# Spreading a transformer's inverse softmax totals on TensorE by matmuls whose weights are columns read with a step of zero

### Which function is being tuned?

```python
q = (x1 @ Wq).reshape(B, N, H, hd).transpose(0, 2, 1, 3)      # B=128, N=128, H=4, hd=32
k = (x1 @ Wk).reshape(B, N, H, hd).transpose(0, 2, 1, 3)
v = (x1 @ Wv).reshape(B, N, H, hd).transpose(0, 2, 1, 3)
scores = jnp.einsum('bhnd,bhmd->bhnm', q, k) / np.sqrt(hd)
scores = jnp.where(adjacency[None, None] > 0, scores, -1000000000.0)
attn = jax.nn.softmax(scores, axis=-1)
o = jnp.einsum('bhnm,bhmd->bhnd', attn, v)
o = o.transpose(0, 2, 1, 3).reshape(B, N, D)
o = o @ Wo + bo
x2 = _layernorm(x1 + o, g2, be2)
```

### Which lines change?

TensorE builds the spread and turned inverses itself. For each tile and head, one matmul has the 128 x 1 column of `inv` as its weights, read with a step of zero as 128 x 32, and the identity as its moving data; it writes 32 partitions of the bank. GpSimd's spread, its buffer and its semaphore are gone; TensorE waits for the reciprocals, and VectorE's next reciprocals wait for the turn. Beside this, the semaphore that a setup step of VectorE raises is another one (`rows_ready` for `row_step`), and the counts that GpSimd and TensorE wait for there are changed to suit.

```diff
 GPSIMD = """
...
-    m_skip:0 m_skip:1 t_rstd1:0 t_rstd0:1 t_rstd1:1 t_rstd0:2 t_spread_inv:0 t_rstd0:3 t_rstd1:2 t_rstd2:0
-    t_spread_inv:1 t_rstd1:3 t_rstd2:1 t_spread_inv:2 t_rstd2:2 t_spread_inv:3 m_skip:2 m_skip:3 m_skip:4 m_skip:5
+    m_skip:0 m_skip:1 t_rstd1:0 t_rstd0:1 t_rstd1:1 t_rstd0:2 t_rstd0:3 t_rstd1:2 t_rstd2:0
+    t_rstd1:3 t_rstd2:1 t_rstd2:2 m_skip:2 m_skip:3 m_skip:4 m_skip:5
...
         nc.gpsimd.tensor_tensor(t["brow"][:, 3, :], t["brow"][:, 3, :], t["brow"][:, 0, :], ALU.add).then_inc(s["row_step"], 1)
-        pool.wait_ge(s["row_step"], 2)
+        pool.wait_ge(s["row_step"], 1)
...
         pe.wait_ge(s["gat_loaded"], 16)
-        pe.wait_ge(s["row_step"], 1)
+        pe.wait_ge(s["rows_ready"], 2)
...
-        x.then_inc(s["row_step"], 1)
+        x.then_inc(s["rows_ready"], 1)
...
     def turn_inverse(g):
-        pe.wait_ge(s["inv_spread"], g + 1)
+        pe.wait_ge(s["inv_ready"], g + 1)
         pe.wait_ge(s["pT_copied"], g * HEADS + 3)
         for k in range(GROUP):
-            x = nc.tensor.transpose(b_invT[:, k, :], T["inv_wide"][:, k, :], t["ident"][:, :])
+            for h in range(HEADS):
+                rows = slice(h * HD, (h + 1) * HD)
+                x = nc.tensor.matmul(b_invT[rows, k, :], T["inv"][:, h, k:k + 1].broadcast_to([P, HD]), t["ident"][:, :],
+                                     start=True, stop=True)
         x.then_inc(s["inv_turned"], 1)
...
     def invert(g):
         dve.wait_ge(s["probs_ready"], (g + 1) * HEADS)
-        after(dve, s["inv_spread"], g)
+        after(dve, s["inv_turned"], g)
         vec.reciprocal(T["inv"][:, :, :], T["total"][:, :, :]).then_inc(s["inv_ready"], 1)
...
-    def spread_inverse(g):
-
-        pool.wait_ge(s["inv_ready"], g + 1)
-        after(pool, s["inv_turned"], g)
-        nc.gpsimd.tensor_copy(T["inv_wide"][:, :, :].rearrange("p k (h d) -> p k h d", h=HEADS),
-                              T["inv"][:, :, :].rearrange("p h k -> p k h").unsqueeze(3).broadcast_to([P, GROUP, HEADS, HD])) \
-            .then_inc(s["inv_spread"], 1)
```

More of the change, by code:

```diff
@@ L231, in allocate @@
         kT=sb("kT", tile), val=sb("tr_val", ring), prob=prob, probT=probT,
-        invT=sb("invT", tile), inv_wide=sb("inv_wide", tile), mixedT=sb("mixedT", tile), res2=sb("res2", tile),
+        invT=sb("invT", tile), mixedT=sb("mixedT", tile), res2=sb("res2", tile),
         top=sb("tr_top", [P, HEADS, GROUP]), total=sb("tr_total", [P, HEADS, GROUP]), inv=sb("tr_inv", [P, HEADS, GROUP]),
@@ L276, in semaphores @@
     s["tr"] = named("tr", "h_turned res0_ready m1_done m1_copied h_done affine x1_ready x1_turned x1T_copied q_done q_copied "
-                       "k_done k_copied v_done v_copied scores_done top_ready probs_ready inv_ready inv_spread p_turned pT_copied "
+                       "k_done k_copied v_done v_copied scores_done top_ready probs_ready inv_ready p_turned pT_copied "
                        "mix_done mix_ready inv_turned invT_copied o_done res2_ready x2_ready")
@@ L404, in split_rows @@
         nc.gpsimd.tensor_tensor(t["bres"][:, :, :], t["brow"][:, 1:7, :], t["bpart"][:, 0, :, :], ALU.subtract).then_inc(s["row_step"], 1)
-        pool.wait_ge(s["row_step"], 3)
+        pool.wait_ge(s["row_step"], 2)
         nc.gpsimd.tensor_copy(t["bpart"][:, 1, :, :], t["bres"][:, :, :]).then_inc(s["parts_ready"], 1)
@@ L409, in split_rows @@
             .then_inc(s["row_step"], 1)
-        pool.wait_ge(s["row_step"], 4)
+        pool.wait_ge(s["row_step"], 3)
         nc.gpsimd.tensor_copy(t["bpart"][:, 2, :, :], t["bres"][:, :, :]).then_inc(s["parts_ready"], 1)
@@ L1485, in rstd_2 @@
         rstd(2, g)
-    def spread_inverse(g):
-        pool.wait_ge(s["inv_ready"], g + 1)
-        after(pool, s["inv_turned"], g)
-        nc.gpsimd.tensor_copy(T["inv_wide"][:, :, :].rearrange("p k (h d) -> p k h d", h=HEADS),
-                              T["inv"][:, :, :].rearrange("p h k -> p k h").unsqueeze(3).broadcast_to([P, GROUP, HEADS, HD])) \
-            .then_inc(s["inv_spread"], 1)
-    return dict(t_rstd0=rstd_0, t_rstd1=rstd_1, t_rstd2=rstd_2, t_spread_inv=spread_inverse)
+    return dict(t_rstd0=rstd_0, t_rstd1=rstd_1, t_rstd2=rstd_2)
 B_TURN, B_UP, B_DOWN = 7, ((0, 1), (2, 3)), (4, 5)
```

### Where does the old version spend its time?

The page is one execution under the profiler, slowest core; times in us unless marked ns, Lnnn a source line. Parts: engine busy times, 40 slices in busy tenths (PEclk is TensorE's granted clock), DMA queues, the critical chain, the costliest instruction groups (busy, mean ns, idle before and its releaser), DMA issues.

```text
span 239.5 us, 4754 instructions; the slowest of 8 cores (236.8 to 239.5 us)
## 1 busy us (share of the span) xinstructions
PE 213.1 (89%) x1467; PEld 167.0 (70%) x1467; DVE 172.6 (72%) x619; ACT 174.8 (73%) x476; POOL 49.4 (21%) x81
## 2 busy tenths in 40 slices
PE   6899999999999989999999997979999897999800
PEld 2769899889885567665888776564868576789700
DVE  0179888799775677566556789799778847259992
ACT  2158798883867397858857835667598999989795
POOL 3046311121100000000000043003304020636462
PEclk9799999999999999999999999999999999999975
DMA  6998000000000000000000000000000000000023
GB/s 123 289 313 254 4 2 3 0 3 3 0 0 3 0 3 3 0 0 0 0 0 3 0 0 4 0 1 3 0 3 1 4 0 0 3 0 3 3 66 110
DMA packets 5322, 7.21 MB, mean 30 GB/s; under 512 B 1201, under 2 KB 3761, under 8 KB 5042
## 3 DMA queue, kind: packets, MB, share of 16 engines
q1 hardware_dynamic: 5008, 6.76, 10.2%
q10 hardware_dynamic: 290, 0.15, 0.2%
HBM read 5.85 MB, written 1.05 MB: 29 GB/s over the span
## 4 chain that ended last, share of the span: by engine, by line
PE 61%; ACT 18%; DVE 11%; issue 6%; DMA 2%; POOL 0%; POOLq 0%; ACTq 0%; SPq 0%; DVEq 0%
PE bank L1068 8%; ACT raw L1319 6%; PE bank L1043 4%; ACT gate L1085 3%; PE bank L666 3%; PE bank L702 3%; PE bank L1021 3%; PE bank L540 3%; PE bank L1023 3%; PE bank L1022 3%; ACT raw L1310 3%; DMA x<-in_xT_dram 2%; PE bank L675 2%; DVE mlp_st L292 2%; PE bank L1198 2%
## 5 line engine op out<-in xcount | busy, mean ns | idle before, releaser
L1085 ACT ACTIVATE gate<-bank,cols 128x512 f32<-128x512 f32 (+2 forms) x78 | 40.7, 563 | 13.6 <-PE bank L1068 11.0
L1476 POOL TENSOR_TENSOR tr_rstd<-tr_mv,half 128x4 f32<-128x4 f32 x12 | 12.2, 1023 | 130.9 <-DVE tr_mv L300 130.9
L1068 PE MATMUL bank<-state,raw 128*128 128x256 f32 (+2 forms) x96 | 28.3, 439 | 0.2
L1021 PE MATMUL bank<-token_high,W_high 128*128 128x256 f32 (+2 forms) x60 | 22.2, 370 | 1.8 <-ACT gate L1085 1.8
L1319 ACT ACTIVATE raw<-bank,tr_top 128x128 f32<-128x128 f32 x64 | 22.7, 411 | 0.0
L1068 PEld LDWEIGHTS bank<-state,raw 128*128 128x128 f32 x96 | 17.6, 190 | 6.9 <-issue 2.9
L1023 PE MATMUL bank<-token_low,W_high 128*128 128x256 f32 (+2 forms) x60 | 19.7, 328 | 0.0
L1022 PE MATMUL bank<-token_high,W_low 128*128 128x256 f32 (+2 forms) x60 | 19.6, 327 | 0.0
L1319 ACT ACTIVATION_READ_ACCUMULATOR raw<-bank,tr_top 128x1 f32 x64 | 16.1, 252 | 0.0
L1099 ACT ACTIVATE gate<-cell 128x512 f32<-128x512 f32 (+2 forms) x22 | 11.1, 510 | 6.0 <-DVE cell L1131 4.3
L832 POOL TENSOR_TENSOR rstd<-mv,half 128x4 f32<-128x4 f32 x8 | 8.2, 1026 | 30.7 <-DVE mv L300 26.6
(11 more groups left out here) (223 smaller groups left out, 571.4 us busy)
## 6 DMA issues: line engine op xcount, KB each, us to landing
raw<-in_lstm_dram SPq DMA_DIRECT2D x2, 1024.0 KB, 10.3
x<-in_xT_dram SPq DMA_DIRECT2D x4, 256.0 KB, 5.5
X<-in_x_dram SPq DMA_DIRECT2D x4, 256.0 KB, 5.5
out_dram<-x SPq DMA_DIRECT2D x8, 128.0 KB, 1.8
Wlate<-in_late_dram SPq DMA_DIRECT2D x1, 704.0 KB, 13.4
rep<-in_affine_dram SPq DMA_DIRECT2D x1, 384.0 KB, 14.1
Wfuse<-in_fuse_dram SPq DMA_DIRECT2D x2, 128.0 KB, 3.4
bg<-bpart SPq DMA_DIRECT2D x9, 0.5 KB, 1.7
```

The costliest lines, as they stand in the source:

```text
L1021: nc.tensor.matmul(bank(t, k, b, g), t["W_high"][:, q, g, :], high, start=True, stop=False)
L1068: nc.tensor.matmul(bank(t, k, b, g), t["raw"][:, 1, q * GATES + g, :], view(L["state"], k, b), start=False, stop=True) \
L1085: nc.scalar.activation(view(L["gate"][g], k, b), bank(t, k, b, g), ACT.Tanh if g == G else ACT.Sigmoid, bias=t["cols"][:, q * GATES + g:q ...
L1476: nc.gpsimd.tensor_tensor(rs[:, :], mv[:, 0, :, 1], t["half"][:, :], ALU.pow).then_inc(s["norms"][n]["rstd_ready"], 1)
```

### How fast was the old version?

| | before |
|---|---|
| time, median of 3 runs | 239.57 us (239.44 to 239.65) |
| the profiled execution | 241.3 us, span of its slowest core 239.5 us |
| TensorE busy (PE) | 213.1 us, 89% of the span |
| TensorE weight loads (PEld) | 167.0 us, 70% |
| ScalarE busy | 174.8 us, 73% |
| VectorE busy | 172.6 us, 72% |
| GpSimd busy | 49.4 us, 21% |
| chain that ended last | PE 61%, ACT 18%, DVE 11%, issue 6% |
| spans of the eight cores | 236.8 to 239.5 us, granted clock 0.973 to 0.984 |

### What did the forecast say?

The prediction took the end to be set first by TensorE, then by ScalarE's copies of turned probabilities; group delays of 0.4 + 0.35 + 0.05 us summed to +0.8 us, giving 240.35 us, range 239.5 to 241.1.

### Faster or slower?

Slower: a run takes 1.8% more time than it did.

The changed kernel takes 243.36 us in the median (four runs, 243.32 to 246.21) where the kernel before took 239.61 us in the same comparison: 3.75 us or 1.6% more by the medians. The ratio is 1.0185 with a 95% interval of 1.0112 to 1.0259; it lies above the ratio of the medians because the single run at 246.21 us counts in it. One core took 244.4 us in that run; why is not known. The kernel became slower, and by far more than the 0.8 us that the sum gave.

A forecast was written before the change was run, and what follows sets the result against it.

The forecast's parts named there:

- the sum: In the transformer: the delays expected from the longer turns of the four groups' inverses, 0.4 + 0.35 + 0.05 = +0.8 us.
- The price of the new matmuls: TensorE's turn of the inverses: sixteen zero-step matmuls cost 1.01 us like the mixing's, against 0.63, so 0.4 more per group.
- The fear that the loads of the column groups would no longer overlap: TensorE's new matmuls: zero-step weight loads lose overlap, costing over 1 us more per group; time passes 241 us.
- +0.4 us to group 0: First group's turn of the inverses on TensorE: all of the added 0.4 us reaches the end.
- +0.35 to group 1: Second group: ScalarE's copy of the turned x1 has under 0.1 us of slack, so nearly all the delay reaches the exponentials.
- +0.05 to groups 2 and 3 together: Last two groups: ScalarE copies group 2's result about 0.5 us after its turn ended, so 0.4 more mostly fits.
- The allowance: The +0.05 us put down for groups 2 and 3 together, for delay that does not fit before ScalarE's copy.
- What GpSimd gave back: Removing GpSimd's four spreads of 0.61 us gives about nothing; its next inverse root may start some 0.35 us sooner.

### Why was the prediction wrong?

The prediction was 240.35 us with a range of 239.5 to 241.1 and a chance of 0.65 for slower; the direction held, the size did not. The main cause of the measured 3.7 us is not in the transformer but in the setup, where the same change drops a wait of GpSimd: with the setup's semaphores alone changed, the kernel took 242.38 us against 239.68, +2.70 us; with them put back into the changed kernel it took 240.66 us, +0.98, which would have lain inside the predicted range.

**What the sum left out, the step that failed.** The prediction told what the change removes and adds by GpSimd's spreads and TensorE's matmuls only. The diff also lowers the count that GpSimd waits for before its first cast, from 2 to 1, and the second count had stood for VectorE's two `avec` products (128 x 128 each, made in the setup). It was not a renaming. GpSimd waits 1.58 us for these products in the profile before, so the row to ask about was there: what will GpSimd do in the time that it no longer waits, and beside what? It subtracts for 1.66 us beside the first product, which then takes 1.67 us instead of 0.28. VectorE is on the chain there, through the powers of a matrix that the setup computes, so the stretch reaches the end: with the setup alone changed, cores whose clock did not fall needed 1.2 to 1.3 us more from the start of their products to their end (13.90 to 238.8 and 13.42 to 238.4 us, against 13.31 to 237.0 us before).

The runs tell what kind of conflict this is. With the products made by a reduction, the same values in the same place beside the same subtraction took 0.47 us for both, and the kernel 240.87 us. So the missing wait and GpSimd's work beside VectorE do little harm of themselves; for the 2.5 us between the two runs it takes this instruction of VectorE's, a product of an fp32 tile of SBUF with a column, written to SBUF. Whether it is the operation or the input (the reduction read one column in place of a tile) that matters was not tested; a row maximum over 128 x 512 of SBUF, 0.69 us, was not held beside the same subtraction, which speaks for the operation. The Trainium skill, Advanced Engine Details and Errata, section VectorE Performance Modes, says that VectorE's second SBUF port is shared with GpSimd and that GpSimd's instructions and VectorE's in a 2-port mode block each other. The trace agrees, 0.28 us against 1.67; that the products ran in such a mode no run shows directly.

**The clock behind it.** The stretch leaves TensorE idle for 1.35 us, and on four of the eight cores the granted clock then is 0.50, the 1.2 GHz level, for about three microseconds. With five matmuls of zeros put into the gap no core of the profile fell, no core of the eight executions took more than 240.5 us, and the kernel took 241.99 us instead of 243.36, so this part is worth 1.37 us. The Trainium skill, TensorE: Matmul & The Clock Gate, section Part 1, describes a gate that lowers TensorE's clock after idleness and has just these two levels; the two levels and the order of events are seen here. As the metric is the slowest of eight cores, a fall on some of them is paid in full, and by the spans at least one core fell in each of the four executions of the changed kernel and of the six with the setup alone changed.

**The three parts**: 0.98 us for the transformer, 1.37 for the clock, and 1.33 left for the held product (241.99 less 0.98 less 239.68), of 3.68 us in all. That these three add up says nothing, as the last is what the others leave; that the held product costs 1.2 to 1.3 us by the spans of single cores does bear it out. The split between setup and transformer, 2.70 and 0.98, was measured from both sides.

**The price of the new matmuls.** The prediction took sixteen matmuls with zero-step weights at the price of the mixing matmuls, 0.4 us more per group than the four transposes. Right: the load takes 110 ns and the matmul 273 ns in both, and the group takes 1.08 us against 0.63, 0.45 more. The fear that the loads of the column groups would no longer overlap did not come true.

**What reaches the end.** The prediction gave +0.4 us to group 0, +0.35 to group 1, +0.05 to groups 2 and 3 together. Measured on one core in the kernel with only the transformer changed: 0.28, 0.46, 0.00 and 0.34. Group 0 lost less than its matmuls cost, since the mixing behind them took 0.87 us on the chain where it had taken 1.01. Over groups 0 and 1 the forecast is 0.75 and the measurement 0.74, but by two misses of 0.1 us that cancel, which is luck. What happens at group 1 was read rightly: ScalarE's copy of the turned x1 had under 0.1 us of slack, and all of the delay went on to the exponentials. The miss is group 3, whose term was put at nearly nothing. Behind its inverses TensorE's list has an up projection of the MLP, the mixing and the next up projection. Before, this last one still waited 0.36 us for ScalarE's copy of its input; with the longer turn TensorE goes through without a wait, and it starts 1.39 us later (209.67 against 208.28 us) on cores that entered the stage 0.32 us apart, so 1.07 us late. Of the 0.34 us, 0.22 arise there and 0.12 in the copies of the turned probabilities just ahead (204.76 against 203.58 us). The allowance had looked at the copy of group 2's inverses only. In all 1.08 us on the span of this core and 0.98 us on the time, against 0.8.

**What GpSimd gave back.** The prediction said about nothing, as no engine on the chain waited for a spread. Nothing measured contradicts it, though no run tests it alone: GpSimd is 2.2 us less busy, and the kernel with only the transformer changed is 0.98 us slower, so what the absent spreads gave back is less than the new matmuls cost.

### What carries over to other kernels?

Read every changed wait count in a diff as a change of schedule: ask which engine the wait held, for how long the trace shows it, what that engine does in the freed time, and which VectorE instruction on the chain then runs beside it. A wait that costs nothing where it stands may be what keeps two engines apart. And a stretch near the start should be followed one step further, to how long TensorE sits idle behind it, since a fall of its clock can cost as much again: here 1.37 us, behind a gap of 1.35 us that left half of the cores at full clock.

### What did the runs show of the hardware?

- A VectorE product (tensor_scalar) of 128 x 128 fp32 from SBUF to SBUF was held for the whole of a GpSimd subtraction of 1 x 768 that had begun 0.08 us earlier: 1.67 us instead of 0.28. That GpSimd used only one partition did not spare VectorE. GpSimd's own instruction was hardly longer, 1.66 against 1.64 us.
- A VectorE reduction over a broadcast column beside the same subtraction was not held (0.47 us for two), nor was a row maximum of 128 x 512 (0.69 us) beside GpSimd in the kernel before.
- A VectorE instruction with two SBUF inputs of 128 x 128 took 0.25 to 0.29 us in the seven turns that did not begin while GpSimd ran, 0.60 beside a GpSimd cast and 0.83 beside the subtraction, and ended 0.15 us after GpSimd's instruction each time. Both kernels pay the 0.60, so the wait of the kernel before had spared the products only.
- Weights of 128 x 32 fp32 read from one column with a step of zero loaded as fast as 32 ordinary columns: 110 ns.
- After the same idle gap of 1.35 us some cores fell to the 1.2 GHz level and some did not, four of eight in each of two profiles, and not the same four. What decides it between cores was not tried.
